# Chains by query tile between the layers and at the end, a ring of six probability tiles, and a new table of placements, in an eight-core attention block

## The chip, the cores and the metric

The kernel runs as one program on the 8 cores of one Trainium2 chip. The cores do the same work on different queries and do not wait for one another. The metric is the device time of the slowest core in microseconds (us); lower is better. A profile is one execution on the slowest of its cores, written down by the hardware profiler.

## The reference

`x` has 2048 tokens of 256 features, `ctx` 1601 tokens of 192 features. There are 16 heads of 64 features, so the inner width is 1024. The block is self-attention, cross-attention and a gated feed-forward, each behind a layer norm and added back to `x`:

```python
def _attn(xq, xc, Wq, Wk, Wv, Wo, bo):
    q = (xq @ Wq).reshape(B, N, HEADS, D_HEAD)
    k = (xc @ Wk).reshape(B, S, HEADS, D_HEAD)
    v = (xc @ Wv).reshape(B, S, HEADS, D_HEAD)
    scores = jnp.einsum('bnhd,bshd->bhns', q, k) * D_HEAD ** (-0.5)
    attn = jax.nn.softmax(scores, axis=-1)
    out = jnp.einsum('bhns,bshd->bnhd', attn, v).reshape(B, N, HEADS * D_HEAD)
    return out @ Wo + bo

def _geglu_ff(x, Wp, bp, Wf, bf):
    a, gate = jnp.split(x @ Wp + bp, 2, axis=-1)
    return a * jax.nn.gelu(gate, approximate=False) @ Wf + bf

x = _attn(_ln(x, g1, b1), _ln(x, g1, b1), Wq1, Wk1, Wv1, Wo1, bo1) + x
x = _attn(_ln(x, g2, b2), context, Wq2, Wk2, Wv2, Wo2, bo2) + x
x = _geglu_ff(_ln(x, g3, b3), Wp, bp, Wf, bf) + x
```

## The kernel before

**Split over the cores and into units.** Each core owns 256 queries, two query tiles of 128, and computes all keys and values for itself. The attention is done in 16 *units* of two heads: units 0 to 7 are the first layer (16 key tiles of 128 tokens), units 8 to 15 the second (13 key tiles). Every matmul of keys, values and feed-forward splits its float32 factors into a high and a low part, so each has three products; queries, sums and the output projection are single products.

**A slot** is one key tile of one unit. TensorE computes its scores for both heads in four matmuls (`scores`, lines 745 and 751; the second of each pair brings the low part of the queries and subtracts the row maximum, which rides in `q_lo`). ScalarE takes the exponential of them (line 957) into one of `RING` = 4 probability tiles, `probs`. GpSimd adds the tile to `sums` (line 718), save the last three tiles of units 7 and 15, which TensorE sums itself. Later TensorE multiplies the tile by the values (`weighted_values`, line 765); tile t+4 may not be written before the value product of tile t and its addition are done. Value products wait in a list, `behind`, and are issued together at a place that the table calls `pv`, or at the next unit's first slot.

**The jobs of other units** are put between the scores of a unit, by the table `PLACES`: a tuple of strings for each unit, one string per slot, read from left to right. In unit u, `q` and `k0` to `k3` project queries and keys of unit u+1 (lines 843 and 819; of a key chunk ScalarE copies the high part at 1010, VectorE forms the low part at 1159, and two DMAs on SP's queue copy it on into `k_one`, 647); `m0` to `m7` are pairs of matmuls with whose results VectorE finds the largest score of each query (TensorE line 782, VectorE line 1108, three PSUM banks of their own); `row` transposes those maxima (847), ScalarE negates them (1026) and a DMA on SP's queue puts them into `q_lo`; `v0` to `v3` project values of a later pair of units (832); `sum` adds up the row sums of unit u-1 on TensorE (861), VectorE takes the reciprocal (1164) and multiplies the output by it (1167), and `y` is the output projection (869), which VectorE adds to the residual `x_own` (1173). `wk` and `wv` split weights into high and low parts on VectorE (1093, 1095), `qk`, `wv` and `wo` load the weights of later units on SP's queue, `ctx0`, `ctx1` transpose the context, `ff0` to `ff11` split the feed-forward weights on ScalarE and VectorE (984, 1132).

TensorE, GpSimd and SP issue their parts of the jobs in the order of the table, VectorE and ScalarE too, with ScalarE's exponential of a slot first in it. Projections, transposes, sums and `y` write a *work bank* of PSUM and wait until its last user has emptied it: two banks inside a unit, four between layers, where the two score banks are free.

**Between.** Where no unit can run, the table `BETWEEN` has three strings each, one for TensorE with GpSimd and SP, one for VectorE and one for ScalarE: `start` (normalise and transpose all tokens, first keys and values), `change` (from unit 7 to unit 8) and `end` (after unit 15). `change` and `end` run as a chain over both query tiles at once: `sum`, reciprocal and product of 256 columns, `y`, addition of 512 columns, statistics, square root (`std`), normalisation (1084), `ln` (four transposes, line 875, then ScalarE's gain and shift, lines 1030 and 1034), and behind it the second layer's query projection or the feed-forward's first matmuls (line 931). At the end ScalarE writes the normalised input twice, rounded and whole, and VectorE takes the difference (1136).

**Feed-forward.** Eight column tiles, each with six up matmuls for the gate and six for the value, GELU on ScalarE, the product, and the down matmuls (912) two tiles later.

## Time and profile before

| | |
|---|---|
| time, median of 3 runs | 565.86 us (565.74 to 566.66) |
| the profiled execution's own time | 565.52 us |
| its span on the slowest core | 563.3 us (the cores: 561.1 to 563.3) |
| TensorE matmul | busy 530.5 us, 94% |
| TensorE weight load | 421.6 us, 75% |
| VectorE | 375.4 us, 67% |
| ScalarE | 301.3 us, 53% |
| GpSimd | 291.3 us, 52% |
| mean granted TensorE clock of the cores | 0.987 to 0.99 of full speed |

The span is what the profiler saw between the first and the last instruction; the time is 2.2 us longer. A granted clock of 1.00 is 2.4 GHz and 0.5 is 1.2 GHz. Matmuls overlap in the records: the next one's record may begin before the last one's ends, so a busy share of 94% does not say that matmuls can not be packed closer, and starts tell more than durations. TensorE's busy time in a row with "x12" is that of a group of 12 matmuls.

### The profile page before, as it was taken

The page shows a single profiled execution, that of the slowest core. Times are in us where ns is not written, and L with a number is a line of the kernel's source. Part 1 is how long each engine was busy: PE and PEld are TensorE (multiplying, and loading weights), DVE is VectorE, ACT ScalarE, POOL GpSimd, SP SyncE. Part 2 cuts the span into 40 slices and gives each one's busy share as a digit, 9 for nine tenths or more (in the row PEclk, how much of TensorE's full clock was granted, in tenths as well). Part 3 has the DMA queues.
Part 4 walks back from the last instruction along what each step waited for, and adds up shares of the span by engine and source line. Part 5 has one row for each costly group of instructions (what it writes and reads, how often), then busy time and mean ns, then how long its engine had stood idle before and what let it go on. Part 6 is the DMA issues. An engine that isn't in the chain of part 4 may idle for free.

```text
span 563.3 us, 9649 instructions; the slowest of 8 cores (561.1 to 563.3 us)
## 1 busy us (share of the span) xinstructions
PE 530.5 (94%) x3550; PEld 421.6 (75%) x3550; DVE 375.4 (67%) x659; ACT 301.3 (53%) x574; POOL 291.3 (52%) x228
## 2 busy tenths in 40 slices
PE   1699999999999999999999999999999999999777
PEld 1488877878878787777677988777877787776467
DVE  5886557657577564756837366577868667698744
ACT  2554556464564645546464646555464746566531
POOL 5331574646546465574876004665756575678400
PEclk9999999999999999999999999999999999999869
DMA  7623204022030220403120113121221462010000
GB/s 204 192 51 80 59 1 94 1 67 57 11 94 2 65 57 11 95 1 85 38 52 18 29 38 79 25 62 27 63 54 34 118 203 60 25 45 11 1 1 20
DMA packets 19388, 31.40 MB, mean 56 GB/s; under 512 B 3085, under 2 KB 11150, under 8 KB 19086
## 3 DMA queue, kind: packets, MB, share of 16 engines
q1 hardware_dynamic: 19342, 30.79, 21.4%
q8 instruction: 29, 0.48, 0.3%
q14 instruction: 17, 0.14, 0.1%
HBM read 15.53 MB, written 0.26 MB: 28 GB/s over the span
## 4 chain that ended last, share of the span: by engine, by line
PE 87%; DVE 7%; ACT 2%; DMA 2%; issue 1%; SPq 0%; DVEq 0%; ACTq 0%
PE attn_out L765 19%; PE work L819 12%; PE scores L745 11%; PE work L832 11%; PE max_scores L782 10%; PE scores L751 9%; DVE part_max L1108 3%; PE work L869 2%; PE work L843 2%; PE scores L832 2%; PE max_scores L931 2%; PE work L861 1%; DMA v_sb<-x 1%; PE scores L912 1%; DVE stats L1074 1%
## 5 line engine op out<-in xcount | busy, mean ns | idle before, releaser
L718 POOL TENSOR_TENSOR sums<-sums,probs 128x512 f32<-128x512 f32 (+1 forms) x194 | 252.4, 1301 | 111.7 <-ACT probs L957 104.1
L957 ACT ACTIVATE probs<-scores 128x512 f32<-128x512 f32 (+1 forms) x232 | 136.9, 598 | 118.0 <-PE scores L751 98.8
L1108 DVE TENSOR_REDUCE part_max<-max_scores 128x1 f32<-128x512 f32 (+2 forms) x256 | 146.8, 626 | 41.5 <-PE max_scores L782 40.2
L745 PE MATMUL scores<-q_hi,k_both 128*128 128x256 f32 (+1 forms) x464 | 132.5, 308 | 0.7 <-ACT probs L957 0.7
L751 PE MATMUL scores<-q_lo,k_one 65*128 65x256 f32 (+1 forms) x464 | 121.0, 283 | 0.3 <-DMA q_lo<-max_rows 0.2
L1159 DVE TENSOR_TENSOR k_both<-work,k_both 64x512 fp32r<-64x512 f32 (+2 forms) x122 | 76.6, 628 | 63.2 <-ACT k_both L1010 61.7
L745 PEld LDWEIGHTS scores<-q_hi,k_both 128*128 128x128 f32 (+1 forms) x464 | 87.0, 187 | 30.8 <-issue 23.5
L765 PE MATMUL attn_out<-probs,v_sb 128*64 128x256 f32 x824 | 106.5, 388 | 0.0
L751 PEld LDWEIGHTS scores<-q_lo,k_one 65*128 65x128 f32 (+1 forms) x464 | 87.4, 188 | 3.1 <-issue 0.7
L782 PE MATMUL max_scores<-k_both,q_hi 128*128 128x512 f32 (+2 forms) x256 | 80.9, 391 | 2.2 <-DVE part_max L1108 0.8
L1010 ACT CAST k_both<-work 64x512 fp32r<-64x512 f32 (+2 forms) x122 | 64.8, 531 | 31.3 <-PE work L819 29.7
L765 PEld LDWEIGHTS attn_out<-probs,v_sb 128*64 128x64 f32 x824 | 52.7, 136 | 33.9 <-issue 7.6
L718 POOL TENSOR_TENSOR sums<-probs 128x512 f32<-128x512 f32 x16 | 20.6, 1288 | 109.0 <-ACT probs L957 90.4
L782 PEld LDWEIGHTS max_scores<-k_both,q_hi 128*128 128x128 f32 x256 | 42.5, 190 | 14.7 <-DVE part_max L1108 8.0
L832 PE MATMUL work<-w_v_parts,xn_hi 128*128 128x256 f32 x232 | 41.8, 282 | 0.0
L1022 ACT COPY v_sb<-work 128x512 f32<-128x512 f32 (+1 forms) x44 | 25.4, 581 | 30.5 <-PE work L832 30.2
L819 PE MATMUL work<-xn_hi,w_k 128*128 128x512 f32 x116 | 37.6, 405 | 0.0
L832 PEld LDWEIGHTS work<-w_v_parts,xn_hi 128*128 128x128 f32 x232 | 34.7, 189 | 1.7 <-issue 0.4
L1164 DVE RECIPROCAL sum_recip<-work 128x256 f32<-128x256 f32 x14 | 24.5, 1749 | 2.5 <-PE work L861 2.5
L1173 DVE TENSOR_TENSOR x_own<-x_own,work 128x512 f32<-128x512 f32 x14 | 9.6, 686 | 23.1 <-PE work L869 23.1
L819 PEld LDWEIGHTS work<-xn_hi,w_k 128*128 128x128 f32 x116 | 21.1, 189 | 4.0
L832 PE MATMUL work<-w_v_parts,xn_lo 128*128 128x256 f32 x116 | 23.3, 282 | 0.0
(144 smaller groups left out, 667.1 us busy)
## 6 DMA issues: line engine op xcount, KB each, us to landing
k_one<-k_both SPq DMA_DIRECT2D x64, 128.0 KB, 2.3
k_one<-k_both SPq DMA_DIRECT2D x48, 100.0 KB, 2.2
w_qk<-wqk SPq DMA_DIRECT2D x16, 256.0 KB, 3.0
v_sb<-x SPq DMA_DIRECT2D x4, 512.0 KB, 7.5
w_v<-wv SPq DMA_DIRECT2D x8, 256.0 KB, 2.6
w_o<-wo SPq DMA_DIRECT2D x16, 128.0 KB, 2.1
v_sb<-wp SPq DMA_DIRECT2D x1, 2048.0 KB, 9.2
k_one<-k_both SPq DMA_DIRECT2D x16, 100.5 KB, 2.2
```

The source lines that it names most:

```text
L718: nc.gpsimd.tensor_tensor(acc, probs[0:rows, (g - 1) % RING, :] if t == 1 else acc, probs[0:rows, g % RING, :], ALU.add).then_inc(sums_add ...
L745: nc.tensor.matmul(dst, k_both[b][a][:, cut], q_hi[b][a][:, :], start=True, stop=False)
L751: last = nc.tensor.matmul(dst, k_one[b][a][:, cut], q_lo[b][:, a, :], start=False, stop=True)
L765: last = nc.tensor.matmul(out_bank[a * HALF:(a + 1) * HALF, 0:QUERIES], values_of(Q)[0:m, t, col:col + HALF], probs[0:m, g % RING, a * QUE ...
L782: nc.tensor.matmul(max_banks[n % 3][:, 0:width], q_hi[T % 2][a][:, i * P:(i + 1) * P], k_both[T % 2][a][:, start:start + width], start=Tru ...
L819: last = nc.tensor.matmul(work[:, 0:width], w_k[0:rows, part, :], src[0:rows, start:start + width], start=(n == 0), stop=(n == len(terms) ...
L832: last = nc.tensor.matmul(work[0:m, (t % 2) * QUARTER:(t % 2 + 1) * QUARTER], src[0:rows, t * P:t * P + m], w_v_parts[Q % 2][0:rows, part, :],
L957: nc.scalar.activation(probs[0:m, g % RING, :], score_banks[g % 2][0:m, :], ACT.Exp, scale=SCALE).then_inc(probs_ready, 1)
L1010: last = nc.scalar.copy(k_both[T % 2][a][rows, start:start + width], work[rows, 0:width])
L1022: nc.scalar.copy(values_of(Q)[0:m, 2 * n:2 * n + tiles, :], work[0:m, 0:tiles * QUARTER].rearrange("p (t n) -> p t n", n=QUARTER)).then_in ...
L1108: nc.vector.tensor_reduce(part_max[:, a * Q_TILES + i, j:j + 1], max_banks[n % 3][:, 0:width], AX.X, ALU.max).then_inc(max_taken, 1)
L1159: last = nc.vector.tensor_tensor(lo, work_of(job)[rows, 0:width], hi.bitcast(FP32), ALU.subtract)
```

## The change

It has four parts.

1. **Chains by query tile.** In `change` and `end` the reciprocal, its product (`rn`), the output projection and its addition (`yt`), statistics, square root, normalisation and transposes (`lt`) are done for one query tile and then the other, with 128 columns where there were 256. At the end ScalarE writes only the rounded input (`ctx_hi`), and VectorE computes the whole one from PSUM itself (two `tensor_scalar` of 128 columns per query tile) before it subtracts. The bias of the next layer is added behind both tiles. The copy of the attention output on ScalarE gets a word of its own, `out`, and the value products that hung on it are issued by `pv`: behind `sum` in `change`, ahead of it in `end`. The GELU table is loaded last.
2. **Six probability tiles.** `RING` is 6 instead of 4. The memory comes from the bias, of which one row of 256 is held instead of three and reloaded for each layer (`load_bias`), and from the weights of queries and keys: queries keep two buffers, raw keys have one, and the low part of the split key weights lies in memory that is given back before the raw ones are placed.
3. **Two loads instead of one.** `load_q` waits for the query projection two units back, `load_k(T)` (`lk` in the table) for the last key chunk of unit T-1. VectorE's split no longer waits for that chunk, as the load does.
4. **Placements.** All strings of `PLACES` and `BETWEEN` are new.

```diff
-RING = 4
+RING = 6
...
 for _u in (1, 2, 3, 4, 5, 6,):
...
-        "pv",
-        "m3",
-        "qk m4",
-        "pv",
-        "m5 v1 m6",
-        "v2",
-        "m7",
-        "sum wk pv row",
+        "pv v0 pv",
+        "m3 lk",
+        "m4",
+        "qk",
+        "m5 v1",
+        "m6 v2",
+        "wk m7",
+        "sum pv row",
...
     "end": (
-        "sum y ln.2",
-        "sum y stats.2 norm.2 ln.2",
-        "table.2 std.2 ln.2",
+        "pv sum yt.0 yt.1 lt.2.0 lt.2.1",
+        "rn.0 rn.1 yt.0 stats.2.0 yt.1 norm.2.0 stats.2.1 norm.2.1 lt.2.0 lt.2.1 bias.2",
+        "out std.2.0 std.2.1 lt.2.0 lt.2.1 table.2",
...
-        w_qk = [sb(f"w_qk{b}", [P, 4, P]) for b in range(2)]
-        w_k = sb("w_k", [P, 4, P], FP32R)
+        w_q = [sb(f"w_q{b}", [P, 2, P]) for b in range(2)]
+        low_memory = ExitStack()
+        w_k_lo = sb("w_k_lo", [P, 2, P], FP32R, low_memory)
+        low_memory.close()
+
+        w_k_raw = sb("w_k_raw", [P, 2, P])
+        w_k_hi = sb("w_k_hi", [P, 2, P], FP32R)
...
+            def load_q(T):
+                sp.dma_start(w_q[T % 2][:, :, :], wqk[layer_of(T)][T % PAIRS, :, 0:2, :]).then_inc(q_loaded[T % 2], 16)
+
+            def load_k(T):
+                sp.dma_start(w_k_raw[:, :, :], wqk[layer_of(T)][T % PAIRS, :, 2:4, :]).then_inc(k_loaded, 16)
+
+            def load_bias(n):
+                sp.dma_start(bias_b[:, 0, :], bias[n * DIM:(n + 1) * DIM].partition_broadcast(P)).then_inc(bias_loaded, 16)
...
+                    elif job[0] == "load_k":
+
+                        sp.wait_ge(work_ready, number["k", job[1] - 1, K_CHUNKS - 1] + 1)
+                        load_k(job[1])
...
+                elif kind == "yt":
+                    _, u, i = job
+                    pe.wait_ge(out_normed, normed(u, i))
+                    pe.wait_ge(wo_loaded[u % 2], 16 * (u // 2 + 1))
+                    last = nc.tensor.matmul(work[:, 0:DIM], o_norm[:, i * P:(i + 1) * P], w_o[u % 2][:, :],
+                                            start=True, stop=True)
+                elif kind == "lt":
+                    _, layer, i = job
+                    pe.wait_ge(normalised, TOKEN_TILES + tiles_through(layer, i))
                     for c in range(DIM_TILES):
-                        for j in range(Q_TILES):
-                            last = nc.tensor.transpose(work[:, c * QUERIES + j * P:c * QUERIES + (j + 1) * P],
-                                                       norm_stage[:, j, c * P:(c + 1) * P], ident[:, :])
+                        last = nc.tensor.transpose(work[:, c * P:(c + 1) * P], norm_stage[:, i, c * P:(c + 1) * P],
+                                                   ident[:, :])
...
+                elif kind == "rn":
+                    _, u, i = job
+                    cut, total = slice(i * P, (i + 1) * P), ("sum", u)
+                    if i == 0:
+                        dve.wait_ge(work_ready, number[total] + 1)
+                    last = nc.vector.reciprocal(sum_recip[:, cut], work_of(total)[:, cut])
...
+                    dve.wait_ge(out_copied, u + 1)
+                    nc.vector.tensor_tensor(o_norm[:, cut], o_raw[:, u % 2, cut], sum_recip[:, cut],
+                                            ALU.mult).then_inc(out_normed, 1)
...
+                    for c in range(DIM_TILES):
+                        last = nc.vector.tensor_scalar(xq_t[:, c, i * P:(i + 1) * P], work_of(job)[:, c * P:(c + 1) * P],
+                                                       gain(layer, c), shift(layer, c), ALU.mult, ALU.add)
+                    last.then_inc(taken(job), 1)
```

What the table moves is seen in the engines' orders of instructions. First TensorE in unit 2, from the score matmul of slot 8 to the row transpose of slot 12 (`attn_out` is the value products, two for each tile, `sums,ones` the sum of the unit before, `max_scores` the maxima of the next unit). Before:

```order
L745 MATMUL scores0<-q_hi01,k_both01 128x256
L751 MATMUL scores0<-q_lo0,k_one01 128x256
L765 MATMUL attn_out<-probs,v_sb 64x256 x6
L745 MATMUL scores1<-q_hi00,k_both00 128x256
...
L745 MATMUL scores0<-q_hi01,k_both01 128x256
L751 MATMUL scores0<-q_lo0,k_one01 128x256
L861 MATMUL work0<-sums,ones 64x256 x2
L765 MATMUL attn_out<-probs,v_sb 64x256 x8
L847 MATMUL work1<-ident,query_max 4x128
L745 MATMUL scores1<-q_hi00,k_both00 128x256
```

Now:

```order
L800 MATMUL scores0<-q_hi01,k_both01 128x256
L806 MATMUL scores0<-q_lo0,k_one01 128x256
L800 MATMUL scores1<-q_hi00,k_both00 128x256
L806 MATMUL scores1<-q_lo0,k_one00 128x256
...
L800 MATMUL scores0<-q_hi01,k_both01 128x256
L806 MATMUL scores0<-q_lo0,k_one01 128x256
L918 MATMUL work0<-sums,ones 64x256 x2
L820 MATMUL attn_out<-probs,v_sb 64x256 x14
L904 MATMUL work1<-ident,query_max 4x128
L800 MATMUL scores1<-q_hi00,k_both00 128x256
```

The three tiles (x6) that stood behind the scores of slot 8 and the four (x8) at slot 12 are one piece of seven (x14) at slot 12; the scores of slots 8 and 9 now follow one another.

The second place is TensorE in unit 9, the last four maxima and the row, slots 7 to 11. Before:

```order
L751 MATMUL scores1<-q_lo1,k_one11 128x256
L782 MATMUL max_scores1<-k_both00,q_hi00 128x402
L782 MATMUL max_scores2<-k_both01,q_hi01 128x402
L782 MATMUL max_scores0<-k_both00,q_hi00 128x402
L782 MATMUL max_scores1<-k_both01,q_hi01 128x402
L745 MATMUL scores0<-q_hi10,k_both10 128x256
...
L751 MATMUL scores1<-q_lo1,k_one11 128x256
L847 MATMUL work1<-ident,query_max 4x128
L745 MATMUL scores0<-q_hi10,k_both10 128x256
```

Now:

```order
L837 MATMUL max_scores1<-k_both00,q_hi00 128x402
L837 MATMUL max_scores2<-k_both01,q_hi01 128x402
L800 MATMUL scores1<-q_hi10,k_both10 128x256
...
L806 MATMUL scores1<-q_lo1,k_one11 128x256
L837 MATMUL max_scores0<-k_both00,q_hi00 128x402
L837 MATMUL max_scores1<-k_both01,q_hi01 128x402
L800 MATMUL scores0<-q_hi10,k_both10 128x256
...
L806 MATMUL scores1<-q_lo1,k_one11 128x256
L918 MATMUL work1<-sums,ones 64x256 x2
L904 MATMUL work0<-ident,query_max 4x128
L800 MATMUL scores0<-q_hi10,k_both10 128x256
```

The last two pairs of maxima stand on either side of a slot's scores instead of side by side, and the sum of the unit before stands ahead of the row transpose.

The third place is VectorE after the last unit, from the last sum to the feed-forward's low input. Before:

```order
L1164 RECIPROCAL sum_recip<-scores 128x256
L1167 TENSOR_TENSOR o_norm<-o_raw,sum_recip 128x256
L1173 TENSOR_TENSOR x_own<-x_own,scores 128x512
L1074 BN_STATS stats<-x_own 128x6 x2
L1077 BN_AGGR moments<-stats 128x2 x2
L1081 RECIPROCAL rstd<-std 128x2
L1084 TENSOR_SCALAR probs<-x_own,moments,rstd 128x256 x2
L1088 TENSOR_TENSOR x_own<-x_own,bias_b 128x512
L1136 TENSOR_TENSOR ctx_lo<-xq_t,ctx_hi 128x512
```

Now:

```order
L1237 RECIPROCAL sum_recip<-scores 128x128
L1245 TENSOR_TENSOR o_norm<-o_raw,sum_recip 128x128
L1237 RECIPROCAL sum_recip<-scores 128x128
L1245 TENSOR_TENSOR o_norm<-o_raw,sum_recip 128x128
L1251 TENSOR_TENSOR x_own<-x_own,scores 128x256
...
L1251 TENSOR_TENSOR x_own<-x_own,work 128x256
L1295 RECIPROCAL rstd<-std 128x1
L1297 TENSOR_SCALAR probs<-x_own,moments,rstd 128x256
...
L1194 TENSOR_SCALAR xq_t<-work,vec_cols 128x128 x2
L1200 TENSOR_TENSOR ctx_lo<-xq_t,ctx_hi 128x2x128
L1194 TENSOR_SCALAR xq_t<-scores,vec_cols 128x128 x2
L1200 TENSOR_TENSOR ctx_lo<-xq_t,ctx_hi 128x2x128
```

Each step of 256 or 512 columns is two of half that, the second tile's addition stands inside the first tile's chain, and two instructions per tile that read PSUM (`xq_t<-work`) stand where ScalarE wrote `xq_t`.

## Rows read from the trace of the kernel before

**Rows 1.** Busy time by stretch: us, PE, PEld, DVE, ACT, POOL, PEclk, DMA share, GB/s

```profile
49.21:320.90 271.69, 271.20 (x1844) 213.89 (x1843) 168.63 (x261) 148.63 (x279) 150.78 (x117) 1.00 0.18 45
320.90:340.00 19.10, 17.40 (x112) 14.76 (x110) 11.17 (x23) 11.07 (x24) 0.00 (x0) 1.00 0.18 51
386.80:511.00 124.20, 123.71 (x837) 97.46 (x835) 93.40 (x164) 73.92 (x146) 77.86 (x61) 1.00 0.27 71
529.90:541.57 11.67, 4.35 (x15) 2.82 (x13) 6.13 (x12) 4.49 (x9) 0.00 (x0) 0.59 0.01 2
541.57:563.30 21.73, 18.91 (x140) 18.57 (x140) 10.37 (x26) 4.31 (x9) 0.00 (x0) 0.89 0.04 13
```

**Rows 2.** Timeline of TensorE, units 3 and 8: start, length, engine, line, operands, wait

```profile
166.05 0.28 PE L745 MATMUL scores<-q_hi,k_both 128*128 128x256 f32 x1
166.17 0.28 PE L751 MATMUL scores<-q_lo,k_one 65*128 65x256 f32 x1
166.38 1.51 PE L765 MATMUL attn_out<-probs,v_sb 128*64 128x256 f32 x12
167.82 0.38 PE L745 MATMUL scores<-q_hi,k_both 128*128 128x256 f32 x1
168.05 0.28 PE L751 MATMUL scores<-q_lo,k_one 65*128 65x256 f32 x1
...
357.93 2.38 PE L765 MATMUL attn_out<-probs,v_sb 128*64 128x256 f32 x20
```

**Rows 3.** Timeline of TensorE, end of unit 8

```profile
353.52 0.53 PE L782 MATMUL max_scores<-k_both,q_hi 128*128 128x400 f32 x2
353.89 0.28 PE L745 MATMUL scores<-q_hi,k_both 128*128 128x256 f32 x1
...
354.37 1.57 PE L782 MATMUL max_scores<-k_both,q_hi 128*128 128x402 f32 x4
...
357.25 0.27 PE L847 MATMUL work<-ident,query_max 128*4 128x128 f32 x1 [0.35 <-DVE query_max L1112]
...
361.24 0.36 PE L751 MATMUL scores<-q_lo,k_one 65*128 65x256 f32 x1 [0.19 <-DMA q_lo<-max_rows]
```

**Rows 4.** Timeline of TensorE, layer change

```profile
322.87 0.63 PE L782 MATMUL max_scores<-k_both,q_hi 128*128 128x400 f32 x2 [0.40 <-ACT q_hi L1015]
...
327.84 2.46 PE L782 MATMUL max_scores<-k_both,q_hi 128*128 128x400 f32 x6
```

**Rows 5.** Timeline of TensorE, start

```profile
29.04 0.50 PE L782 MATMUL max_scores<-k_both,q_hi 128*128 128x512 f32 x1 [0.32 <-DVE part_max L1108]
```

**Rows 6.** Timeline of GpSimd and TensorE, end of unit 15

```profile
515.18 12.82 POOL L718 TENSOR_TENSOR sums<-sums,probs 128x512 f32<-128x512 f32 x8
...
529.32 0.60 PE L861 MATMUL scores<-sums,ones 128*64 128x256 f32 x4
```

**Rows 7.** Timeline of VectorE, TensorE and ScalarE after the last sum

```profile
529.97 1.76 DVE L1164 RECIPROCAL sum_recip<-scores 128x256 f32<-128x256 f32 x1 [0.82 <-PE scores L861]
531.77 0.42 DVE L1167 TENSOR_TENSOR o_norm<-o_raw,sum_recip 128x256 f32<-128x256 f32 x1
532.45 2.05 PE L869 MATMUL scores<-w_o,o_norm 128*128 128x256 f32 x4 [2.52 <-DVE o_norm L1167]
534.53 0.69 DVE L1173 TENSOR_TENSOR x_own<-x_own,scores 128x512 f32<-128x512 f32 x1 [2.34 <-PE scores L869]
536.86 0.73 DVE L1084 TENSOR_SCALAR probs<-x_own,moments,rstd 128x256 f32<-128x256 f32 x2
537.73 1.08 PE L875 MATMUL work<-ident,probs 128*128 128x128 f32 x4 [3.24 <-DVE probs L1084]
538.86 1.02 ACT L1030 ACTIVATE ctx_hi<-work,vec_cols 128x256 fp32r<-128x256 f32 x2 [2.31 <-PE work L875]
541.57 0.79 PE L931 MATMUL max_scores<-ctx_lo,xn_hi 128*128 128x256 f32 x2 [0.40 <-DVE ctx_lo L1136]
```

**Rows 8.** Timeline of TensorE, unit 8: a value job that waits for its work bank

```profile
339.92 0.39 PE L832 MATMUL work<-w_v_parts,ctx_hi 128*128 128x256 f32 x1 [0.92 <-DVE k_both L1159]
```

More of the change, by code:

```diff
@@ L346, in between @@
             jobs.append((kind, u, n[0]))
-        elif kind in ("sum", "y"):
-            jobs.append((kind, u - 1))
+        elif kind in ("sum", "rn", "yt", "out"):
+            jobs.append((kind, u - 1, *n))
         else:
@@ L1052, in _ @@
                         exp(*step.tile)
+                    elif job[0] == "out":
+                        copy_out(job[1])
                     else:
                         job_part(job)
-                if step.tile is not None and step.copy_out is not None:
+                if step.copy_out is not None:
                     copy_out(step.copy_out)
```

318 lines of the change are left out of this document (183 added, 135 removed), and 31 rows, old and new, of the table BETWEEN.

## Prediction, made before the changed kernel had run

> **What bounds the kernel now.** I read the busy time by stretch first. From 49 to 321 us TensorE is busy for 271.2 of 271.7 us, from 387 to 511 us for 123.7 of 124.2; the layer change leaves it idle for 1.7 us, and the end chain is open: 4.35 us of work in 11.67, at a mean granted clock of 0.59 [rows 1]. So the path is TensorE's own queue, and time can leave in two ways: TensorE's work itself gets shorter, or one of its few waits goes. "Busy" cannot show the first, because matmuls overlap in the records. So I read starts, not durations, in the timeline of one unit. A score matmul follows the one before it after 0.12 us (166.05, 166.17). The first value product after a score comes after 0.21 instead of 0.12; three tiles of value products hold the queue from 166.38 to 167.82, 1.44 us; and the second score matmul after them comes 0.23 after the first [rows 2]. Five tiles in one piece last 2.38 where three last 1.51 [rows 2], so a tile costs (2.38 - 1.51) / 2 = 0.435, three cost 1.305, and the rest is the price of going in and out: 0.09 + 0.135 + 0.11 = **0.33 us for every separate stretch of value products**, however long it is.
>
> The waits come next. A pair of maximum matmuls holds the queue 0.37 us (353.52 to 353.89), two pairs without work between them last 1.57 instead of 0.53 + 0.37 = 0.90, so 0.67 is lost; behind them the row transpose waits 0.35 for the last maximum, and the next unit's first score 0.19 for the row's transfer [rows 3].
>
> **The change, part by part.**
>
> *Fewer stretches of value products.* Counted in the order of both programs (stretches of value products or sums between other work), unit 0 has 5 instead of 6, units 1 to 6 have 5 instead of 6 each, unit 7 with the layer change 7 instead of 9, unit 8 has 3 instead of 4, unit 15 has 4 instead of 5; units 9 to 14 keep theirs. That is 11 fewer, 10 of them ahead of unit 15: 10 x 0.33 = **3.3 us**. The six probability tiles pay for it: a tile may now wait longer for its product. In units 1 to 6 the new stretch holds seven tiles with a ring of six, so the exponential of tile 11 cannot start until the product of tile 5, at the head of that stretch, is done. Queued behind it on ScalarE are only the next exponential and the row copy; TensorE reaches tile 11's product 6 x 0.435 = 2.6 us later, which covers it. At the lower bound a stretch saves nothing (0), at the upper also the new waits it might have hidden; I take the rows.
>
> [...]
>
> *Maxima spread out.* Two pairs stood together in units 6, 8, 9 and 13 and stand apart now; the layer change and unit 14 still have such places. 4 x 0.67, less a quarter because VectorE has as many maxima to take as before, is 2.0. In units 8 and 9 the row keeps its slot, but the maxima before it end earlier, and in unit 9 the sum now goes ahead of it: two waits of 0.35, 0.7 together; the 0.19 for the transfer I leave. **2.7 us**, between 1.2 and 3.6.
>
> *Layer change.* The query projection moves one value job ahead of where it was, so the first maximum no longer waits 0.40 for it. Further back six maximum matmuls take 2.46 where 0.53 + 2 x 0.37 = 1.27 would do, 1.2 lost [rows 4]; now three pairs stand at the head and the weight split on VectorE falls among later ones, so VectorE begins its queue of maxima sooner, but ends bound by itself again. Two separate products and two separate transposes come in. Bounds: 0.4 lost to 1.6 gained; **0.9**, as the 0.40 goes for certain and half of the 1.2.
>
> *Start and unit 0.* The two first pairs of maxima are parted by a key job; the second waited 0.32 for VectorE [rows 5]. The first value weight split moves behind two normalisations, and in unit 0 a value job goes ahead of the first maximum. **0.4**, between 0 (VectorE does all it did, only later) and 1.5 (the split leaves the normalisation's way altogether).
>
> *Unit 15.* One stretch less, and early feed-forward splits moved; but GpSimd adds tiles without a pause, eight in 12.82 us, to 528.0, and the part of the last sum that needs them starts on TensorE 1.3 us after that [rows 6]. TensorE can gain 1.3 before it waits for GpSimd. **0.8**, between 0 and 1.3.
>
> *End chain, by query tile.* Before, from the sum to the third pair of up matmuls: 541.57 - 529.97 = 11.6 us [rows 7]. Now: a little over half of the reciprocal's 1.76 and of the product's 0.42 are 0.95 + 0.3; twice that, 2.5 us, and the second tile is ready, while TensorE multiplies the first. With 0.26 to hand over (532.19 to 532.45) and half of 2.05 the second product ends at 3.8; its addition is 0.4. VectorE then owes the first tile's normalisation, 0.55. From the whole addition's end, 535.22, to the normalisation's start, 536.86, 1.64 passed; I charge this unhalved, as it is hand-overs for the most part: 6.4. Normalisation 0.38; to the activations 1.27 passed (537.59 to 538.86), half the transposes less, 0.75: 7.5. Two half activations 0.75: 8.25, where up matmuls can start. VectorE now makes its own copy from PSUM instead of waiting for ScalarE's second pair of activations: about 1.0, so 9.3. 11.6 - 9.3 = **2.3 us**. If no step shrinks with its width, 1.2; if the first tile hides the second's statistics too, 3.4.
>
> *Moved at no price.* Weights for keys and queries come as two transfers instead of one; bias as three. Raw and low key weights share memory, so a load waits for the last key chunk. In units 8 and 9 that wait stands at the head of SP's queue with the eight key copies behind it; these are for the next unit, nine slots later, and the split stands nine slots off as well. If this cover went, the next unit's first scores would wait. In units 10 to 14, unit 13's maxima aside, jobs change places without a wait to remove: TensorE is idle for 0.5 us of 124.2 from 387 to 511 us [rows 1]. Nothing is to be gained there, and up to 1.5 could be lost (four units, a slip of one pair's 0.37 each).
>
> **Sum.** 3.3 + 2.7 + 0.9 + 0.4 + 0.8 + 2.3 = 10.4. The profiled execution took 565.52 us (span 563.3), 0.34 under the median of the three runs. 565.5 - 10.4 = **555.1 us**.
>
> **The rivals.**
>
> 1. *Merging buys nothing*: 555.1 + 3.3 = 558.4. For it: a stretch's price is read at its edges, where records are modelled. Against: 1.51 and 2.38 us differ by two tiles exactly, and the rest does not grow with them. Chance 0.10. [...]
> 2. *The waits come back elsewhere.* VectorE is busy for 93.4 of 124.2 us in the second layer [rows 1]; what is spread in units 6, 8, 9 and 13 then stalls in the slots beside it, and the layer change gains nothing: 555.1 + 2.7 + 0.9 = 558.7, with unit 15 at zero 559.5. Against: the slots that take the maxima now held no other work of VectorE's. Chance 0.17.
> 3. *The clock holds through the end chain.* TensorE's pauses there shrink from 2.5 and 3.2 us [rows 7]. The granted clock was 0.89 over the last 21.73 us [rows 1]; between levels 0.5 and 1 that is 4.8 us at the low one, 2.4 of loss, and 0.5 more in the products before it: 555.1 - 2.9 = 552.2. Against: the second product still ends with pauses of some microseconds on either side. Chance 0.08. The Trainium skill (TensorE: Matmul & The Clock Gate, HAM oscillation) advises against long pauses between bursts of matmuls, because the clock falls in them; the rows agree that it fell, and by that advice shorter pauses speak for this rival.
> 4. *Slower.* TensorE's projection jobs share two work banks inside a unit. One value job waited 0.92 for VectorE to empty a bank [rows 8]. The new places set the third and fourth key chunks side by side in units 10 to 13, and pack unit 8's and 9's second slot. From 12 such waits among the 41 key and value jobs of units 8 to 14 on, the gain is gone; with 15, 555.1 + 13.8 = 568.9. Against: between the second and fourth chunk lie a stretch of products, a score and another chunk, over 2 us. Chance 0.04.
>
> **How the numbers follow.** Taken as independent, the bounds of the terms (1.2, 1.0, 0.7, 0.65 and 1.1 us, and 0.75 for units 10 to 14) make 2.3 us either way, 552.8 to 557.4 for the forecast, which has 0.60; rivals 0.10, 0.17, 0.08, 0.04; 0.01 is left for no change at all. The range holds the forecast, rivals 1 and 2 up to 560.2, and rival 3 down to 551.5. About 0.2% (1.1 us) is what a measurement of this kernel can tell from no change. Faster 0.94, same 0.02, slower 0.04.
>
> **What would show it.** Right: value stretches of up to seven tiles that leave a rest of some 0.33 us; pairs of maxima in units 6, 8, 9 and 13 at 0.37; unit period in the first layer shorter by 0.33; third up pair 9.3 us after the last sum. Wrong: a unit period unchanged; waits on work banks in units 10 to 14; GpSimd ending after TensorE's last score group by more than a sum's length; an end chain still near 11 us.

## The result and the profile after

| | before | after |
|---|---|---|
| time, median | 565.98 us | 560.14 us |
| ratio, 95% interval | | 0.9896 (0.9879 to 0.9913) |
| the profiled execution's own time | 565.52 us | 559.93 us |
| its span on the slowest core | 563.3 us | 557.5 us |
| TensorE matmul | 530.5 us | 525.4 us |
| VectorE | 375.4 us | 377.9 us |

The kernel is 1.0% faster. 555.1 us had been forecast, within 551.5 to 560.2: the sign is right, but only 5.8 of 10.4 us came, and the time lies at the very edge of the range. Where they went is read first from the starts of the score matmuls, from one unit's first score to the next unit's, on the slowest core of each trace:

| stretch | before, us | after, us | difference | forecast |
|---|---|---|---|---|
| start of the span to the first transpose | 11.81 | 11.00 | -0.8 | 0 |
| from there to the first score | 37.40 | 36.61 | -0.8 | -0.4 |
| unit 0 | 32.68 | 31.61 | -1.1 | -0.3 |
| units 1 to 5 | 172.65 | 171.26 | -1.4 | -1.7 |
| unit 6 | 28.89 | 29.04 | +0.2 | -0.8 |
| unit 7 and the layer change | 52.66 | 51.14 | -1.5 | -1.6 |
| units 8 and 9 | 50.71 | 48.21 | -2.5 | -2.0 |
| units 10 to 12 and 14 | 100.17 | 99.70 | -0.5 | 0 |
| **unit 13** | **23.98** | **29.58** | **+5.6** | **-0.5** |
| unit 15 and the end | 52.35 | 49.35 | -3.0 | -3.1 |

The forecast column spreads the terms of the sum: 0.33 for a stretch of value products, 0.5 for a place where maxima stood together, 0.35 for each of two row waits. The first line is the arrival of the input, which varies from core to core (10.4 to 11.8 us before, 10.2 to 11.6 after) and is no part of the change. One line stands out: outside unit 13 the kernel gained 11.4 us (0.8 of it the input's arrival), and unit 13 lost 5.6. The other seven cores of this execution lost in unit 13 too, but less: it takes 25.9 to 28.2 us there, where all eight cores had 24.0 before.

The busy time by stretch shows what kind of loss it is (columns as in [rows 1]). The stretches are units 0 to 7 with the chain behind them, the end of the layer change, units 10 to 12, the head of unit 13, its rest with unit 14, the chain from the reciprocal to the third up pair, and what follows:

```profile
47.61:315.30 267.69, 267.05 (x1835) 213.14 (x1833) 172.54 (x265) 147.01 (x282) 150.93 (x117) 1.00 0.19 47
315.30:334.50 19.20, 17.61 (x122) 15.72 (x120) 11.17 (x23) 11.12 (x24) 0.00 (x0) 1.00 0.11 35
378.87:454.41 75.54, 75.54 (x521) 60.39 (x520) 54.37 (x99) 43.94 (x88) 46.18 (x37) 1.00 0.31 88
454.41:463.00 8.59, 5.29 (x19) 3.96 (x19) 1.77 (x3) 2.08 (x6) 1.58 (x2) 0.65 0.32 56
463.00:508.15 45.15, 45.03 (x302) 34.29 (x299) 34.47 (x63) 27.23 (x55) 30.04 (x23) 0.99 0.18 43
526.39:536.58 10.19, 4.17 (x13) 2.40 (x14) 8.26 (x21) 3.65 (x8) 0.00 (x0) 0.61 0.01 2
536.58:557.50 20.92, 18.02 (x141) 17.67 (x140) 10.39 (x26) 3.80 (x8) 0.00 (x0) 0.94 0.04 13
```

Before, TensorE was idle for 0.5 us in all from unit 10 to the end of unit 14 [rows 1]. Now the head of unit 13 has 5.29 us of matmuls in 8.59, at a mean granted clock of 0.65. TensorE's timeline there names the wait:

```profile
454.41 0.47 PE L800 MATMUL scores<-q_hi,k_both 128*128 128x256 f32 x1
458.18 0.58 PE L806 MATMUL scores<-q_lo,k_one 65*128 65x256 f32 x1 [3.30 <-DMA k_one<-k_both]
458.56 0.41 PE L800 MATMUL scores<-q_hi,k_both 128*128 128x256 f32 x1
458.77 0.41 PE L806 MATMUL scores<-q_lo,k_one 65*128 65x256 f32 x1
458.98 0.54 PE L874 MATMUL work<-ctx_hi,w_k_hi 128*128 128x400 f32 x1
459.32 0.54 PE L874 MATMUL work<-ctx_lo,w_k_hi 128*128 128x400 f32 x1
```

The first low score waits 3.30 us for the key copies into `k_one`. After it a matmul of 400 columns follows the one before it after 0.34 us (458.98, 459.32) instead of 0.18: the clock has fallen to the lower level, 1.2 GHz. So of the loss 3.3 us is the wait, and the remaining 2.3, with the 0.5 that unit 13 should have gained, is work at half the clock.

Why the copies are late shows on SP's queue in unit 12. First before, then after (columns: start, length of the issue, engine, line, transfer, count):

```profile
440.18 5.87 SPq L647 DMA_DIRECT2D k_one<-k_both  x6
446.38 0.33 SPq L674 DMA_DIRECT2D v_sb<-wp  x1
446.76 0.43 SPq L675 DMA_DIRECT2D ctx_stage<-wf  x1
448.38 1.11 SPq L647 DMA_DIRECT2D k_one<-k_both  x2
```

```profile
432.09 1.12 SPq L696 DMA_DIRECT2D k_one<-k_both  x2
439.29 0.33 SPq L659 DMA_DIRECT2D w_k_raw<-wqk  x1
439.66 1.10 SPq L696 DMA_DIRECT2D k_one<-k_both  x2
441.09 0.33 SPq L729 DMA_DIRECT2D v_sb<-wp  x1
441.47 0.43 SPq L730 DMA_DIRECT2D ctx_stage<-wf  x1
441.95 3.86 SPq L696 DMA_DIRECT2D k_one<-k_both  x4
```

`wp` and `wf` are the feed-forward's weights, 3 MB, the word `lff` of the table. Before, six of the eight key copies of unit 13 went out ahead of them and two behind; now four go ahead and four behind. And the load leaves later: 11.8 us after unit 12's first score (429.30) instead of 9.3 (437.07), because `load_k`, moved to slot 1, waits at the head of SP's queue for the fourth key chunk, with everything else behind it. How long a copy takes when it stands behind the load is seen in the answer on the copies of line 696 from 438 to 447 us after the change:

```profile
DMA to landing us min/median/max: 2.2/12.5/13.4
```

The two copies ahead of the load took 2.2 and 2.3 us, the four behind it 12.0 to 13.4. The last copy left at 445.1 us; TensorE wanted it at 454.9 and went on at 458.2. Before, the last two took 11.0 and 11.3 us, and the later one landed at 460.2, 2 us ahead of unit 13's first score (462.53).

Elsewhere the trace shows much of what was forecast, and some waits that were not. The stretch of seven tiles in unit 6 lasts 3.19 us, against 1.51 + 1.90 for three and four tiles apart, and the row behind it waits (TensorE's timeline):

```profile
270.25 0.87 PE L837 MATMUL max_scores<-k_both,q_hi 128*128 128x512 f32 x2
...
272.01 3.19 PE L820 MATMUL attn_out<-probs,v_sb 128*64 128x256 f32 x28
275.57 0.27 PE L904 MATMUL work<-ident,query_max 128*4 128x128 f32 x1 [0.37 <-DVE query_max L1169]
```

In unit 9 the last two pairs of maxima stand apart, yet last 0.62 to 0.64 us where a free pair lasts 0.53:

```profile
369.35 0.53 PE L837 MATMUL max_scores<-k_both,q_hi 128*128 128x400 f32 x2
370.21 0.62 PE L837 MATMUL max_scores<-k_both,q_hi 128*128 128x400 f32 x2
371.15 0.64 PE L837 MATMUL max_scores<-k_both,q_hi 128*128 128x402 f32 x2
372.12 0.64 PE L837 MATMUL max_scores<-k_both,q_hi 128*128 128x402 f32 x2
```

And the end chain, which answers to [rows 7], in the timeline of all engines:

```profile
526.39 0.96 DVE L1237 RECIPROCAL sum_recip<-scores 128x128 f32<-128x128 f32 x1 [0.27 <-PE scores L918]
...
527.93 0.67 PE L932 MATMUL scores<-w_o,o_norm 128*128 128x256 f32 x2 [1.59 <-DVE o_norm L1245]
...
533.51 0.81 ACT L1096 ACTIVATE ctx_hi<-scores,vec_cols 128x128 fp32r<-128x128 f32 x2 [0.72 <-PE scores L938]
...
534.45 0.73 DVE L1194 TENSOR_SCALAR xq_t<-scores,vec_cols 128x128 f32<-128x128 f32 x2 [0.34 <-ACT ctx_hi L1096]
...
535.59 0.77 PE L994 MATMUL max_scores<-ctx_hi,xn_hi 128*128 128x256 f32 x2 [2.12 <-DVE xq_t L1194]
...
536.58 0.63 PE L994 MATMUL max_scores<-ctx_lo,xn_hi 128*128 128x256 f32 x2
```

The chain from reciprocal to third up pair is 10.19 us instead of 11.6. Part of both numbers is the clock, as other cores of the same executions show (busy time of the chain on core 0 before and on core 2 after):

```profile
528.99:539.63 10.64, 3.38 (x12) 2.32 (x13) 6.12 (x12) 4.41 (x8) 0.00 (x0) 0.69 0.01 2
522.63:532.38 9.75, 3.65 (x12) 2.19 (x13) 8.25 (x21) 3.65 (x8) 0.00 (x0) 0.73 0.01 3
```

Before, four cores took 11.6 us, with the clock low from 2.1 to 2.3 us behind the reciprocal's start on, and four took 10.65, where it fell 2 us later. After, two cores took 10.19, with the clock low from 2.3 us on, and six took 9.75 to 9.90. So the change took 1.4 us out of the chain where the clock fell early and 0.9 where it fell late.

In the profile shown, the first up pair reads only `ctx_hi`, which is done at 534.32, but it starts at 535.59: it waits for VectorE's `xq_t`. That is the wait, ahead of the feed-forward, for the last users of work banks 2 and 3. The second query tile's transposes lie in one of these (the name `scores`), and since the change it is VectorE that empties it last.

### The profile page after: what moved, and what is told of

Read it like the earlier page. It is cut to its first block, busy times and chain, and to the rows that moved or that the text cites. A ratio compares the mean times of both kernels' runs of the same rounds, so it can differ in the third digit from the quotient of the medians.

```text
span 557.5 us, 9657 instructions; the slowest of 8 cores (553.5 to 557.5 us)
## 1 busy us (share of the span) xinstructions
PE 525.4 (94%) x3550; PEld 422.1 (76%) x3550; DVE 377.9 (68%) x672; ACT 297.8 (53%) x577; POOL 291.2 (52%) x228
## 4 chain that ended last, share of the span: by engine, by line
PE 85%; DVE 8%; DMA 3%; ACT 1%; issue 1%; SPq 1%; DVEq 0%; ACTq 0%
PE attn_out L820 18%; PE work L874 13%; PE scores L800 11%; PE work L888 11%; PE max_scores L837 9%; PE scores L806 9%; DVE part_max L1165 3%; DMA k_one<-k_both 2%; PE work L900 2%; PE work L926 2%; PE scores L888 2%; PE max_scores L994 2%; PE work L918 1%; DMA v_sb<-x 1%; PE scores L975 1%; DVE v_sb L1146 1%
## 5 line engine op out<-in xcount | busy, mean ns | idle before, releaser
L1020 ACT ACTIVATE probs<-scores 128x512 f32<-128x512 f32 (+1 forms) x232 | 133.6, 598 | 94.8 <-PE scores L806 77.8
L800 PE MATMUL scores<-q_hi,k_both 128*128 128x256 f32 (+1 forms) x464 | 129.4, 302 | 0.4 <-ACT probs L1020 0.4
L820 PE MATMUL attn_out<-probs,v_sb 128*64 128x256 f32 x824 | 104.1, 387 | 0.0
L1074 ACT CAST k_both<-work 64x512 fp32r<-64x512 f32 (+2 forms) x122 | 64.9, 532 | 31.4 <-PE work L874 30.1
L837 PE MATMUL max_scores<-k_both,q_hi 128*128 128x512 f32 (+2 forms) x256 | 79.3, 387 | 1.0 <-DVE part_max L1165 0.4
L888 PE MATMUL work<-w_v_parts,xn_hi 128*128 128x256 f32 x232 | 43.2, 288 | 0.0
L1222 DVE TENSOR_TENSOR q_lo<-work,q_hi 64x256 fp32r<-64x256 f32 x28 | 11.8, 421 | 28.0 <-ACT q_hi L1079 27.8
L1079 ACT CAST q_hi<-work 64x256 fp32r<-64x256 f32 x56 | 20.6, 367 | 3.2 <-PE work L900 2.6
```

Source lines behind the costliest of these rows:

```text
L800: nc.tensor.matmul(dst, k_both[b][a][:, cut], q_hi[b][a][:, :], start=True, stop=False)
L820: last = nc.tensor.matmul(out_bank[a * HALF:(a + 1) * HALF, 0:QUERIES], values_of(Q)[0:m, t, col:col + HALF], probs[0:m, g % RING, a * QUE ...
L837: nc.tensor.matmul(max_banks[n % 3][:, 0:width], q_hi[T % 2][a][:, i * P:(i + 1) * P], k_both[T % 2][a][:, start:start + width], start=Tru ...
L888: last = nc.tensor.matmul(work[0:m, (t % 2) * QUARTER:(t % 2 + 1) * QUARTER], src[0:rows, t * P:t * P + m], w_v_parts[Q % 2][0:rows, part, :],
L1020: nc.scalar.activation(probs[0:m, g % RING, :], score_banks[g % 2][0:m, :], ACT.Exp, scale=SCALE).then_inc(probs_ready, 1)
L1074: last = nc.scalar.copy(k_both[T % 2][a][rows, start:start + width], work[rows, 0:width])
```

## The experiments

Theory A: the key copies of unit 13 lie behind the 3 MB load on SP's DMA queue, and that alone costs the missing time. Rival B: SP, held by `load_k`'s wait, sends them too late. The first three kernels tell these apart; the fourth goes to the wait at the end.

**The load at the end of unit 12** (e1 in the expectations), behind the row's transfer:

```diff
-        "m0 k1 pv lff",
+        "m0 k1 pv",
...
-        "y wo wv",
+        "y wo wv lff",
```

> The load of the feed-forward weights (lff, 3 MB in two transfers) moves from slot 2 of unit 12 to its last slot, behind the row's transfer; nothing else changes. Theory A (the key copies of unit 13 lie behind this load in the DMA queues): the first scores of unit 13 wait for nothing, unit 13 takes 24.0 us from first score to first score instead of 29.6, the granted clock stays at 1.00 from 455 to 465 us, and the time is 560.1 - 5.6 = 554.5 us. Rival B (SP is held by load_k's wait in slot 1, and the copies go out too late by themselves): the copies leave SP as late as before, the wait for k_one stays at about 3 us, and the time stays near 560.

Measured: 554.94 us, ratio 0.9803 (0.9778 to 0.9829). Unit 13 takes 23.42 us, 0.56 less than before the change, and its head (the busy time of the same 8.59 us) is full:

```profile
455.05:463.64 8.59, 8.59 (x56) 6.86 (x55) 5.15 (x10) 6.09 (x14) 4.23 (x5) 1.00 0.72 208
```

Theory A holds and B in its pure form falls: SP's wait was left where it was, the copies still leave SP up to 443.4 us, and they land in 2.2 to 2.3 us. With this one word moved the kernel takes what had been forecast for the change. Whether the copies wait for their turn behind the load or share the transfer engines with it was not taken apart, as every transfer here is issued on SP's queue.

**`load_k` behind the fourth key chunk's copies**, the load left in slot 2:

```diff
-        "lk",
+        "",
...
-        "m2",
+        "m2 lk",
```

> load_k of unit 12 moves from slot 1 to slot 4, behind the third key chunk's job, so SP no longer stands in its wait with the copies of chunks 1 to 3 and the feed-forward load behind it; the load keeps its place in slot 2. Theory A: the load leaves SP some 3.5 us earlier in the unit, so the four copies behind it land some 3 us earlier, and the wait of 3.3 us shrinks to between 0 and 0.8: 554.5 to 556. Rival B: the same, fully gone, 554.5. If the load's time in the queues alone decides, whenever it starts, the wait stays at 3 us and the time at 560.

Measured: 557.63 us, 0.9838 (0.9800 to 0.9876), above the 554.5 to 556 that the theories gave. The load leaves 8.5 us into the unit instead of 11.8, and the wait for `k_one` is gone, as expected: that the copies came too late took both the load ahead of them and its leaving later. But 1.5 us of the loss stays in unit 13 (24.9 us on seven cores, against 23.4 with the load at the end), in a wait that none of the theories had named (TensorE's timeline):

```profile
458.43 0.42 PE L874 MATMUL work<-ctx_hi,w_k_hi 128*128 128x400 f32 x1 [1.26 <-DVE w_k_lo L1152]
```

The key weights of unit 14 now stand behind the 3 MB too; the four copies behind it land just in time, but the weights' split is late, and with it the first key job of unit 13. The time also holds something that has nothing to do with the load. On the two slowest cores of the profiled execution the clock was low for 3.4 us in the start, which took 37.9 us there and 36.5 to 36.8 on the others (first transpose to first score, on cores 6 and 0):

```profile
11.69:49.59 37.90, 31.56 (x173) 27.22 (x174) 32.28 (x77) 18.13 (x32) 10.34 (x8) 0.95 0.38 101
12.32:48.79 36.47, 30.55 (x174) 26.04 (x175) 32.26 (x77) 18.14 (x32) 10.36 (x8) 1.00 0.40 102
```

So the trace gives this place of the load 1.5 us, and not the whole 2.7 between 557.63 and 554.94.

**The load behind all key copies**, at the end of slot 3:

```diff
-        "m0 k1 pv lff",
-        "m1 k2 k3",
+        "m0 k1 pv",
+        "m1 k2 k3 lff",
```

> The feed-forward load moves from slot 2 to the end of slot 3 of unit 12, behind all copies of the key chunks, with load_k's wait left where it is. Theory A: the key copies land at once, but the row of unit 13, which leaves SP 23 us into the unit, now lies behind the rest of the load: the first scores wait for q_lo instead of k_one, by 0 to 4 us, and the time is between 554.5 and 560. Rival B: key copies leave no earlier than before, so the wait for k_one stays at 3 us.

Measured: 558.41 us, 0.9866 (0.9840 to 0.9892), inside the range of A. The copies land in 2.2 us, and the victim is the row of 2 KB:

```profile
454.10 0.47 PE L800 MATMUL scores<-q_hi,k_both 128*128 128x256 f32 x1
456.92 0.55 PE L806 MATMUL scores<-q_lo,k_one 65*128 65x256 f32 x1 [2.35 <-DMA q_lo<-max_rows]
```

Here too it differs from core to core: unit 13 takes 23.6 to 27.5 us. So in each of the three places something that is issued behind the load and is soon needed is late, key copies, key weights or the row; it is not a kind of transfer.

**The bank wait at the end** (e4). The wait for banks 2 and 3 moves to the first instruction that writes them:

```diff
-            for bank in range(2, 4):
-                used = max((uses[job] for job in uses if bank_of[job] == bank), default=0)
-                pe.wait_ge(work_taken[bank], used)
...
             def down(f):
                 pe.wait_ge(hidden_done, f + 1)
+                for bank in range(2, 4) if f == 0 else ():
+                    used = max((uses[job] for job in uses if bank_of[job] == bank), default=0)
+                    pe.wait_ge(work_taken[bank], used)
```

> As e1, and TensorE's wait for the last users of work banks 2 and 3 moves from ahead of the feed-forward's first up matmul to ahead of its first down matmul, which is the first to write them. Theory: after the change the first up pair waits 2.12 us, until VectorE has read the second query tile's transposes out of bank 2 or 3; without that it starts when ScalarE's second tile is done, some 0.9 us earlier, and the third pair waits for VectorE's low part: 0.6 to 0.9 us below e1, 553.6 to 553.9. Rival: the clock or the third pair's wait takes it back, and the time is e1's.

Measured: 554.77 us, 0.9797 (0.9772 to 0.9821), against 554.94 on the same chip: no difference. Yet the wait is gone on all cores: the first up matmul starts 7.7 to 7.8 us after the reciprocal instead of 8.8, the third pair 9.0 to 9.1 instead of 9.75. From the first to the last up matmul, the eight cores take 16.4 to 17.5 us with the wait and 16.8 to 18.1 without.

On cores whose clock did the same in both kernels, the gain is there. Four cores of either execution had it low for 6.8 us; from the reciprocal to the end they take 30.8 to 31.0 us with the wait and 30.0 to 30.1 without (core 6 of each, then the slowest core without):

```profile
520.80:551.77 30.97, 21.42 (x152) 19.68 (x152) 18.64 (x47) 7.38 (x16) 0.00 (x0) 0.89 0.03 10
521.11:551.14 30.03, 21.96 (x152) 19.87 (x152) 18.64 (x47) 7.37 (x16) 0.00 (x0) 0.89 0.03 10
520.85:552.21 31.36, 23.18 (x152) 21.38 (x152) 18.62 (x47) 7.36 (x16) 0.00 (x0) 0.80 0.03 10
```

The mean span over all cores and executions compared fell by 0.5 us (551.6 to 551.1). But the slowest core sets the time, and in the profiled execution it is one whose clock stood at 0.81 behind the chain; so the rival of this run held for the time. What is left at the end is a question of the clock, and the run with filled gaps below asks it.

The next runs stand on this kernel and undo one part each. **Value products apart**, for the 0.33 us per stretch:

```diff
 for _u in (1, 2, 3, 4, 5, 6,):
...
-        "qk",
+        "qk pv",
```

> On top of e4, units 1 to 6 get back one separate stretch of value products at slot 8 (three tiles there and four at slot 12, as before the change, instead of seven at slot 12). Theory (0.33 us for each separate stretch): each of these units is 0.33 us longer from first score to first score (34.58 becomes 34.91 in units 2 and 3), 2.0 us in all: 556.8 us. Rival (merging buys nothing, and the units became shorter for another reason, such as the value job that moved): the periods stay at 34.58 and the time at 554.8.

Measured: 557.96 us, 0.9866 (0.9851 to 0.9880). Units 1 to 5 are longer by 0.35, 0.30, 0.30, 0.27 and 0.36 us, which is the forecast's 0.33, so rival 1 of the prediction falls. Unit 6 is longer by 1.42: with four tiles instead of seven between the last maxima and the row, the row waits 1.40 for VectorE:

```profile
279.59 0.27 PE L904 MATMUL work<-ident,query_max 128*4 128x128 f32 x1 [1.40 <-DVE query_max L1169]
```

Before the change the row had no wait there, with as many tiles ahead of it. Now the table sets VectorE's split of key weights ahead of the last maxima (`wk m7`, before: behind them); whether that is why was not tried.

**Maxima together** (e6), last two pairs of units 8 and 9:

```diff
-        "m5 v2",
-        "m6 v3",
-        "m7",
+        "m5 v2 v3",
+        "",
+        "m6 m7",
```

> On top of e4, units 8 and 9 have their last two pairs of maxima side by side again in slot 8, and the third value job in slot 7, as before the change. Theory (0.67 us lost for two pairs without work between them, and the row waits 0.35 more for the last maximum): each of the two units is 0.7 to 1.1 us longer, 1.4 to 2.2 in all: 556.2 to 557.0 us. Rival (the gain in these units came from the sum's and the value products' places): no change, 554.8.

Measured: 554.82 us, 0.9814 (0.9797 to 0.9830). Units 8 and 9 are longer by 0.37 and 0.32, and unit 10 gives back 0.16; the rest is less than the interval. Because the sixth pair had stayed a slot early, a second kernel put it back to slot 7 (`""`, `"m5 v2 v3"`, `"m6 m7"`):

> On top of e4, units 8 and 9 have their last three pairs of maxima as before the change: the sixth in slot 7 with the value jobs, the last two side by side in slot 8 (in e6 the sixth pair had stayed in slot 6, so slot 7 was empty and VectorE had caught up). Theory (maxima without enough other work between them cost 0.67 us for the two pairs together, and more for the sixth behind them): each unit 0.7 to 1.1 us longer than in e4, 24.6 to 25.0 and 25.0 to 25.3 us; unit 10 gives back up to 0.2; time 556.0 to 556.8. Rival (0.33 a unit is all there is, as in e6): 24.3 and 24.6, time 555.2.

Measured: 555.15 us, 0.9807 (0.9788 to 0.9826). Again 0.39 and 0.36 a unit: the theory's 0.7 to 1.1 missed. Side by side the two pairs last 1.49 us instead of 0.90; spread, three pairs still lose 0.1 each. So spreading takes 0.4 of the 0.67 away and not all of it.

**Row ahead of the sum** in units 8 and 9:

```diff
-        "sum row",
-        "pv wk wo",
+        "row wk",
+        "sum pv wo",
```

> On top of e4, in units 8 and 9 the row transpose stands at slot 10 again with the key weight split, and the sum of the unit before stands with the value products at slot 11, as before the change; the maxima stay apart. Theory (the row waits 0.35 us for the last maximum when nothing stands between; sum and products in one stretch save one entry of 0.33): between 0 and 0.35 longer for each unit, time 554.8 to 555.5. If the sum's place were what made unit 9 1.77 us shorter between the two traces: more than 1 us longer in unit 9, 556.5.

Measured: 554.47 us, 0.9798 (0.9773 to 0.9823). Unit 8 is unchanged, unit 9 longer by 0.28, of which unit 10 gives back 0.2. Together with the maxima this explains 1.0 of the 2.5 us that units 8 and 9 gained; the stretch less in unit 8 is 0.33 more, by its price. The rest, mostly in unit 9's first slot (0.42) and its last (0.37), was not traced by a run.

**Start and unit 0 as before**, with all three strings of `start` and the table of unit 0 (only their heads here):

```diff
-        "q k0",
-        "pv",
-        "v0 m0 k1",
+        "k0 q pv",
+        "qk pv",
+        "m0 v0 k1",
```

> On top of e4, the start and unit 0 have the placements of before, with load_k put behind the last key chunk. The prediction had 0.4 us for the start and 0.33 for unit 0's stretch; between the two traces the first score came 1.6 us earlier and unit 0 was 1.07 us shorter, of which 0.8 is the input's arrival on the profiled core. Theory by the traces: unit 0 is 1.0 us longer and the first score, counted from the first transpose, 0.8 later: 556.6 us. By the prediction's terms: 555.5.

Measured: 556.54 us, 0.9840 (0.9825 to 0.9855). From the first transpose to the first score it is 37.4 to 37.8 us on the eight cores instead of 36.5, and unit 0 takes 32.69 instead of 31.60: 2.0 us, where the prediction had 0.73.

**The reciprocal whole**, its product too, for both query tiles in one instruction:

```diff
-                    cut, total = slice(i * P, (i + 1) * P), ("sum", u)
+                    whole = u == UNITS - 1
+                    if whole and i == 1:
+                        return
+                    cut, total = slice(0, QUERIES) if whole else slice(i * P, (i + 1) * P), ("sum", u)
```

> On top of e4, the reciprocal and its product at the end are done for both query tiles in one instruction each, while all steps behind them stay by tile. Theory (the chain's length is set by when the first tile is ready): from the reciprocal's start to the third up pair 9.9 us instead of 9.0, as the first product starts 0.95 later; time 555.6. Rival (VectorE's own sum of work sets the end, and two halves cost more than one whole): 9.0 to 9.3, time 554.8 or less.

Measured: 556.54 us, 0.9840 (0.9825 to 0.9855). The chain is 9.9 to 10.4 us instead of 9.0, as the theory had it. The time grew by more than that (555.6 was expected): on the two slowest cores of the profiled execution the clock was low for 13.7 us, where no core of e4 had it low for more than 10.2.

**Gaps filled** (e9). This kernel adds matmuls that nobody reads to e4:

```diff
+            def fill(n):
+                for _ in range(n):
+                    nc.tensor.matmul(max_banks[2][:, 0:QUERIES], w_p_hi[:, 0, 0:P], w_p_hi[:, 0, 0:QUERIES],
+                                     start=True, stop=True)
+
+            FILL = {("yt", UNITS - 1, 0): 10, ("yt", UNITS - 1, 1): 2, ("lt", 2, 0): 8, ("lt", 2, 1): 6}
...
+            fill(7)
             pe.wait_ge(ff_weights_ready, FF_PIECES)
...
+                            if c == 0 and done is gate_ready:
+                                fill(4)
                             pe.wait_ge(ff_input_lo, Q_TILES)
```

> On top of e4, TensorE gets work whose results nobody reads, in the gaps of the end chain: 10, 2, 8, 6, 7 and 4 matmuls of 256 columns on the high part of the up weights, written to a PSUM bank that is overwritten later (0.12 us each at a granted clock of 1.00, 4.4 us in all). Rival 3 of the prediction (the clock holds when TensorE's pauses shrink): the granted clock stays at 1.00 through the chain, where it is 0.5 for 7 to 13 us in the runs so far; the up stage (first to last up matmul) shrinks from 16.4 to 18.1 us to about 15.6 on all cores, the chain loses some tenths to the filling where it overlaps, and the time is 553.0 to 553.8 us. If the clock falls in any case: the filling costs 0.5 to 2 us, 555.3 to 556.8.

Measured: 552.87 us, 0.9769 (0.9750 to 0.9789), the fastest of all. The first filling in TensorE's timeline, and the chain and the feed-forward in the view by stretch:

```profile
520.75 1.45 PE L944 MATMUL max_scores<-xn_hi 128*128 128x256 f32 x10
522.50 0.67 PE L932 MATMUL scores<-w_o,o_norm 128*128 128x256 f32 x2 [0.30 <-DVE o_norm L1259]
```

```profile
520.80:529.65 8.85, 7.45 (x51) 6.27 (x50) 7.71 (x21) 3.47 (x9) 0.00 (x0) 1.00 0.00 1
529.65:549.80 20.15, 17.34 (x140) 16.78 (x140) 10.93 (x27) 3.95 (x9) 0.00 (x0) 1.00 0.04 14
```

The clock stays at 1.00 through chain and feed-forward, and from first to last up matmul all eight cores take 16.0 us. The chain itself did not grow: 8.8 us to the third up pair, against 9.0.

## Why the prediction was right or wrong

**What bounds the kernel: right for the units.** Where TensorE's queue got shorter (units 1 to 5, 8 and 9), the unit did by as much; where it was made to wait (unit 13), the slowest core lost the wait in full, and nearly as much again through the clock. At the end a wait less was time less on cores with the same clock, but not on the slowest, as e4 showed.

**Moved at no price: the step that failed.** It says of the two loads and of `load_k`'s wait that they cost nothing, and weighs that wait in units 8 and 9 only, by the slots to the next use. For units 10 to 14 it allows "a slip of one pair's 0.37 each", which looks at TensorE's jobs. Both miss SP in unit 12: `lff` is a 3 MB load on the same queue, the change sets two more key copies behind it, and `load_k`'s wait makes it leave 2.5 us later. Moving `lff` alone gives 5.2 us back (560.14 to 554.94), so this term, which had 0 and should have had +5.2 to 5.6, is the distance between forecast and result, to within 0.2 us. That the other misses, below, cancel is luck, and so is it that 560.14 still lies in the range: its upper edge was set by rivals 1 and 2, and no bound in it allowed for a late copy. What it needed was in the trace before: the last two copies behind the load took 11 us to land, and had 2 us to spare. The Trainium skill (DMA: Bandwidth & Descriptors, Queues, rings and completion order) says that SP owns one row of rings, one on each DMA engine, and that each engine takes a ring's descriptors in order. The trace agrees, with 2.2 and 2.3 us ahead of the load and 12.0 to 13.4 behind it.

**Merged stretches: right in mechanism and size**, 0.27 to 0.36 a stretch when they are parted again, against 0.33. Unit 6 is the exception: it got 0.2 us longer, not 0.8 shorter, as its maxima and its row wait for VectorE; there rival 2 came about.

**Maxima and rows: right in sum, not in parts.** Units 8 and 9 gained 2.5 us against 2.0. But spreading the maxima is worth 0.4 a unit, less than the 0.5 taken, and the sum ahead of the row 0.28 in unit 9 and nothing in unit 8, against 0.35 in each. In unit 8 there is no sum to put ahead, and its row still waits 0.34 us.

**Start and unit 0: mis-sized**, 2.0 us instead of 0.7, where the term's upper bound and the stretch together are 1.8. The 0.4 held little more than the one wait of 0.32 [rows 5]; that the whole start, and then unit 0, would shorten by a microsecond each lay outside the bounds by a little.

**Layer change: right in sum**, 1.5 against 1.6 with its stretches. The wait of 0.40 is gone, but the three pairs of maxima that now stand together have one of 0.37 for VectorE; no run took the parts apart. (The forecast's own two parts, 0.4 and half of 1.2, make 1.0 and not 0.9.)

**Unit 15 and the end: right in sum, in part by luck.** Unit 15 gained the 0.8 that was forecast (19.02 to 18.23 us up to the reciprocal). The chain gave 1.4 of 2.3, and 0.8 that was not forecast came from the up matmuls behind it, on a core whose clock was low for 10.2 us where the core profiled before had 13.7.

**End chain: a wait that was not seen.** Forecast 9.3, measured 10.19 on the profiled core and 9.75 on most. The prediction lets the up matmuls start at 8.25, when ScalarE's halves are done; they started at 9.20, behind VectorE's copy, since the change moved the last reader of that bank from ScalarE to VectorE. Without that wait the third pair comes at 9.0. The base of 11.6 was one of the four slow cores; on the others the chain had 10.65 before. That half-width steps are worth their halves is shown for the reciprocal and its product, which lengthen the chain by 0.9 to 1.4 when they are whole; the other steps were not tried.

**Rival 3, the clock**, did not come about by the change (the up stage still began at the lower level, though the low stretch got shorter, 10.2 or 13.7 us before and 6.8 or 10.2 after), but e9 shows that its reasoning was sound: with the pauses filled the clock stays at 2.4 GHz, and 1.9 us go. The Trainium skill (TensorE: Matmul & The Clock Gate, HAM oscillation) advises against long pauses between bursts; the trace agrees, at 1.00 over the chain with the gaps filled against 0.61 in the profile after the change. Rival 4 (slower) did not come about: no wait on work banks was added in units 8 to 14; the 0.92 of [rows 8] is still the only one.

## What to carry to other kernels

When a placement moves work, write down for every queue that issues transfers what now stands behind its largest transfer, and what each of those must land before; behind 3 MB a copy of 2 KB came 2.35 us late, one of 100 KB 3.30. Put a large load where nothing that is needed soon follows it. And where a chain of small steps leaves TensorE waiting, look at the clock behind the chain before shortening the chain: filling the gaps took 1.9 us off the slowest core, taking a wait of 1 us out 0.2, which is less than the interval.

## What the hardware showed that was not expected

The granted clock stayed at the lower level for 6.8, 10.2 or 13.7 us at the end, differing from core to core of one execution, while the same cores, in the run without the bank wait, agreed to 0.1 us from the first score of unit 0 to that of unit 15. So two kernels with the same chain can differ by a microsecond on their slowest core. On two cores of the run without the bank wait (0 and 1), and on two of the run with `load_k` moved (2 and 3), the clock fell to a granted 0.81 behind the chain, which is neither of the two levels, with TensorE busy all the time (core 0 of the run without the bank wait, busy time in stretches of 2 and 3 us):

```profile
533.00:536.00 3.00, 3.00 (x28) 3.00 (x27) 2.25 (x6) 0.95 (x2) 0.00 (x0) 1.00 0.00 0
536.00:538.00 2.00, 2.00 (x18) 2.00 (x17) 1.01 (x4) 0.47 (x1) 0.00 (x0) 0.88 0.00 0
538.00:540.00 2.00, 2.00 (x17) 2.00 (x16) 0.83 (x3) 0.47 (x1) 0.00 (x0) 0.81 0.00 0
```

The Trainium skill (TensorE: Matmul & The Clock Gate, Seeing it yourself) tells of a third state at 13/16 of the clock, 0.81, which a peak-current limit sets for a whole die. The value is the one seen; but in both runs the other two cores of the same die stayed at 1.00, and so did all eight in the run with filled gaps. What sets it for two cores alone stays open.
